# A GNN kernel on one core: the last chunk of both plain edge sums added column by column, and a ring of four row buffers in the third edge stage

**Profile.** How to read it: one execution, slowest core, us unless ns; L and a number is a source line. 1 busy time by engine, 2 the same in 40 slices (tenths; PEclk the granted TensorE clock), 3 DMA queues, 4 the chain that set the end, 5 groups by cost and what they waited for, 6 DMA issues and landing times. The chain is left out here.

```text
span 9508.2 us, 68049 instructions
## 1 busy us (share of the span) xinstructions
PE 2697.6 (28%) x14951; PEld 1890.5 (20%) x14951; DVE 4945.4 (52%) x13882; ACT 938.3 (10%) x1711; POOL 6946.8 (73%) x7263
## 2 busy tenths in 40 slices
PE   5533211001000000000199400000044666666661
PEld 4422210001000000000033100000023444444441
DVE  9999654122233333333622222222257998989884
ACT  5200000000000000000177300000010000000000
POOL 7777777767777777777577777777667777777764
PEclk9999999996555555555599755555566777777775
DMA  1244332321222222222266311111234333333321
GB/s 46 67 164 167 131 107 86 124 93 57 53 67 61 67 68 68 68 68 63 95 228 232 136 48 56 46 53 53 65 87 150 135 136 134 136 133 136 138 98 53
DMA packets 374929, 944.33 MB, mean 99 GB/s; under 512 B 149927, under 2 KB 170539, under 8 KB 347368
## 3 DMA queue, kind: packets, MB, share of 16 engines
q0 software_dynamic: 232128, 246.24, 11.3%
q1 hardware_dynamic: 69544, 354.58, 9.8%
q10 hardware_dynamic: 73088, 341.95, 9.3%
HBM read 503.59 MB, written 438.68 MB: 99 GB/s over the span
## 5 line engine op out<-in xcount | busy, mean ns | idle before, releaser
L537 POOL DMA_INDIRECT edges_rows<-table,edges_idx x3328 | 3148.4, 946 | 1020.3 <-issue 1020.0
L537 POOL DMA_INDIRECT edges_rows<-x,edges_idx x1664 | 1570.8, 944 | 531.6 <-issue 506.6
L326 POOL DMA_INDIRECT first_rows<-table,first_src x1344 | 1289.3, 959 | 409.7 <-issue 409.7
L629 DVE TENSOR_TENSOR_SCAN edges_run<-edges_keep,edges_run,edges_rows 128x64 f32 x1664 | 444.8, 336 | 1638.9 <-DMA edges_rows<-x,edges_idx 1601.1
L629 DVE TENSOR_TENSOR_SCAN edges_at<-edges_factors,edges_at 128x64 f32<-128x64 f32 x3432 | 844.2, 325 | 0.0
L457 DVE TENSOR_TENSOR_SCAN first_rows<-first_flags,first_rows 128x64 f32<-128x64 f32 x1664 | 401.4, 323 | 682.3 <-DMA first_rows<-table,first_src 379.0
L1072 DVE TENSOR_TENSOR edges_delta<-edges_rows,edges_at 128x256 f32<-128x256 f32 x26 | 11.3, 436 | 1309.1 <-DMA edges_rows<-table,edges_idx 1309.1
L1126 PE MATMUL edges_score<-edges_w_edge,edges_attr 128*128 128x32 f32 x416 | 93.9, 402 | 1999.4 <-DMA edges_attr<-in_e 1999.4
L1702 PE MATMUL edges_turned<-g_ident,edges_rows 128*128 128x128 f32 x1664 | 498.4, 390 | 475.7 <-DMA edges_rows<-table,edges_idx 377.5
L151 PE MATMUL first_count<-first_oh_lo,first_oh_hi 128*98 128x128 bf16 x3328 | 404.1, 315 | 804.0 <-DVE first_oh_lo L125 804.0
L744 PE MATMUL carry_ps<-g_ident,carry_both 128*68 128x128 f32 (+1 forms) x10 | 3.0, 422 | 2185.8 <-DVE carry_rpk L690 2185.8
(11 more groups left out here) (298 smaller groups left out, 5996.9 us busy)
## 6 DMA issues: line engine op xcount, KB each, us to landing
run_softmax<-edges_run SPq DMA_DIRECT2D x52, 2304.0 KB, 8.4
at_dst<-first_zeros ACTq DMA_DIRECT2D x26, 4224.0 KB
edges_at<-at_dst ACTq DMA_DIRECT2D x26, 4224.0 KB, 13.3
run_sum<-first_rows SPq DMA_DIRECT2D x26, 2048.0 KB, 7.5
edges_rows<-table,edges_idx POOLq DMA_INDIRECT x3328
edges_attr<-in_e ACTq DMA_DIRECT2D x26, 2048.0 KB
weight<-edges_weight ACTq DMA_DIRECT2D x26, 2048.0 KB
run_sum<-edges_run SPq DMA_DIRECT2D x26, 2048.0 KB, 7.1
```

Source lines behind the costliest of these rows:

```text
L326: pool.indirect_dma_start(out=rows[:, k, u, :], out_offset=None, in_=io["x"] if ch < RAW else dram["table0"], in_offset=bass.IndirectOffse ...
L537: pool.indirect_dma_start(out=rows[:, slot, u, 0:width], out_offset=None, in_=table, in_offset=bass.IndirectOffsetOnAxis(ap=idx[:, slot, u ...
L629: return nc.vector.tensor_tensor_scan(out=flat[:, ds(f + rw, STEP, rw)], data0=keep, data1=dflat[:, ds(df, STEP, dw)], initial=flat[:, ds( ...
```

**Old kernel.**

| what | value |
|---|---|
| median of 3 runs | 9509.34 us (9507.92 to 9510.52) |
| the profiled execution | 9510.05 us, its span 9508.2 us |
| GpSimd (POOL) busy | 6946.8 us, 73% of the span |
| VectorE (DVE) busy | 4945.4 us, 52% |
| TensorE (PE) busy | 2697.6 us, 28% |
| ScalarE (ACT) busy | 938.3 us, 10% |
| gathers of the first stage from its table | 1344, 0.959 us each, idle before them 409.7 us |
| gathers of the third stage | 1664, 0.944 us each, idle before them 531.6 us |
| stores of running sums | 26 of 2048 KB in the first stage, 26 in the third |

**Task.**

```python
# layer 0
w = inv_sqrt_out[edge_src] * inv_sqrt_in[edge_dst]
h_out = jax.ops.segment_sum(h[edge_src] * w[:, None], edge_dst, num_segments=n)
# layer 2
agg = jax.ops.segment_sum(x[src], dst, num_segments=x.shape[0])
h = (x + agg) @ W + b
```

**Change tried.** In both stages the last chunk (number 25) is no longer scanned by feature. Its 64 columns are gathered onto eight semaphores of eight columns each, and as soon as eight have landed, VectorE adds them one after the other: the column is the column before it times that column's flag, plus the gathered rows, one instruction over 128 partitions and 64 features. The chunk is stored in three pieces of 32, 24 and 8 columns. The third stage gets a ring of four row buffers, scanned in place, straight-line code in place of loops, and its whole source index (1664 columns) in one load. The helpers `gather_ring`, `scan_ring`, `add_columns` and `store_ring` serve both stages.

```diff
@@ -52,6 +52,9 @@
 LOW = 2048
 HIST = RAW + 1
 ZROWS = 4
+TAIL = 8
+TAILS = STEP // TAIL
+RING3 = 4
 BIG = 1.0e30
 LN_EPS = 1e-5
 ds = bass.ds
@@ -258,6 +261,60 @@
     step(nc.vector.reciprocal(t.factor[:, :], t.factor[:, :]))
+def gather_ring(pool, ch, ring, rows, table, src, s_rows, s_tail):
+    k = ch % ring
+    for u in range(STEP):
+        sem = s_rows[k] if ch < CHUNKS - 1 else s_tail[u // TAIL]
+        pool.indirect_dma_start(out=rows[:, k, u, :], out_offset=None, in_=table,
+                                in_offset=bass.IndirectOffsetOnAxis(ap=src[:, ch * STEP + u:ch * STEP + u + 1], axis=0)
+                                ).then_inc(sem, 16)
+def scan_ring(dve, nc, ch, ring, rows, keep, s_scan):
+    k = ch % ring
+    if ch:
+        dve.wait_ge(s_scan, ch)
+    for f in range(FEAT):
+        line = rows[:, k, :, :].rearrange("p j f -> p (j f)")[:, ds(f, STEP, FEAT)]
+        last = nc.vector.tensor_tensor_scan(out=line, data0=keep, data1=line,
+                                            initial=rows[:, (ch - 1) % ring, STEP - 1, f:f + 1] if ch else 0.0,
+                                            op0=ALU.mult, op1=ALU.add)
+    last.then_inc(s_scan, 1)
+def add_columns(dve, nc, g, ring, rows, s_scan, s_tail, s_column):
+    ch, k = CHUNKS - 1, (CHUNKS - 1) % ring
+    dve.wait_ge(s_scan, ch)
+    for u in range(STEP):
+        if u % TAIL == 0:
+            dve.wait_ge(s_tail[u // TAIL], 16 * TAIL)
+        if u:
+            dve.wait_ge(s_column, u)
+        nc.vector.scalar_tensor_tensor(out=rows[:, k, u, :], in0=rows[:, k, u - 1, :] if u else rows[:, (ch - 1) % ring, STEP - 1, :],
+                                       scalar=g["keep"][:, ch * STEP + u:ch * STEP + u + 1], in1=rows[:, k, u, :],
+                                       op0=ALU.mult, op1=ALU.add).then_inc(s_column, 1)
+def store_ring(sp, ring, rows, store, s_scan, s_column, s_out):
+    for ch in range(CHUNKS - 1):
+        sp.wait_ge(s_scan, ch + 1)
+        sp.dma_start(store[:, ch * STEP:(ch + 1) * STEP, :], rows[:, ch % ring, :, :]).then_inc(s_out[ch % ring], 16)
+    for a, b in ((0, STEP // 2), (STEP // 2, STEP - TAIL), (STEP - TAIL, STEP)):
+        sp.wait_ge(s_column, b)
+        sp.dma_start(store[:, (CHUNKS - 1) * STEP + a:(CHUNKS - 1) * STEP + b, :], rows[:, (CHUNKS - 1) % ring, a:b, :]
+                     ).then_inc(s_out[(CHUNKS - 1) % ring], 16)
+    for k in range(ring):
+        sp.wait_ge(s_out[k], 16 * (len(range(k, CHUNKS, ring)) + (2 if k == (CHUNKS - 1) % ring else 0)))
 def first_phase(nc, io, g, dram):
     with ExitStack() as stack:
         m = Memory(nc, stack, "first")
@@ -276,6 +333,7 @@
         s_scan, s_zeros, s_upto, s_total = m.sem("scanned"), m.sem("zero_filled"), m.sem("upto"), m.sem("total")
         s_rows = [m.sem(f"rows{k}") for k in range(RING)]
         s_out = [m.sem(f"out{k}") for k in range(RING)]
+        s_tail, s_column = [m.sem(f"tail{n}") for n in range(TAILS)], m.sem("columns")
         block = stack.enter_context(nc.Block())
         store = dram["run_sum"].rearrange("(p j) f -> p j f", p=P)
@@ -293,12 +351,7 @@
                 sp.wait_ge(s_table, part + 1)
                 sp.dma_start(node_view(dram["table0"])[:, blocks_of(part), :], x[:, blocks_of(part), :]).then_inc(s_store, 16)
-            for ch in range(CHUNKS):
-                sp.wait_ge(s_scan, ch + 1)
-                sp.dma_start(store[:, ch * STEP:(ch + 1) * STEP, :], rows[:, ch % RING, :, :]).then_inc(s_out[ch % RING], 16)
-            for k in range(RING):
-                sp.wait_ge(s_out[k], 16 * len(range(k, CHUNKS, RING)))
+            store_ring(sp, RING, rows, store, s_scan, s_column, s_out)
         @block.gpsimd
         def _(pool):
@@ -322,11 +375,7 @@
                     pool.wait_ge(s_out[k], 16 * (ch // RING))
                     pool.wait_ge(s_scan, ch - RING + 2)
-                for u in range(STEP):
-                    pool.indirect_dma_start(out=rows[:, k, u, :], out_offset=None,
-                                            in_=io["x"] if ch < RAW else dram["table0"],
-                                            in_offset=bass.IndirectOffsetOnAxis(ap=t.src[:, ch * STEP + u:ch * STEP + u + 1],
-                                                                                axis=0)).then_inc(s_rows[k], 16)
+                gather_ring(pool, ch, RING, rows, io["x"] if ch < RAW else dram["table0"], t.src, s_rows, s_tail)
         @block.vector
         def _(dve):
@@ -450,14 +499,8 @@
                 dve.wait_ge(s_rows[k], 16 * STEP * (ch // RING + 1))
                 if ch < RAW:
                     step(nc.vector.tensor_tensor(rows[:, k, :, :], rows[:, k, :, :], bc(t.factor[:, :], FEAT), ALU.mult))
-                if ch:
-                    dve.wait_ge(s_scan, ch)
-                for f in range(FEAT):
-                    line = rows[:, k, :, :].rearrange("p j f -> p (j f)")[:, ds(f, STEP, FEAT)]
-                    last = nc.vector.tensor_tensor_scan(out=line, data0=t.keep[:, ch % 2, :], data1=line,
-                                                        initial=rows[:, (ch - 1) % RING, STEP - 1, f:f + 1] if ch else 0.0,
-                                                        op0=ALU.mult, op1=ALU.add)
-                last.then_inc(s_scan, 1)
+                scan_ring(dve, nc, ch, RING, rows, t.keep[:, ch % 2, :], s_scan)
+            add_columns(dve, nc, g, RING, rows, s_scan, s_tail, s_column)
         @block.scalar
         def _(act):
@@ -542,75 +585,40 @@
 def sum_phase(nc, io, g, dram, tag, table, extra):
     with ExitStack() as stack:
         m = Memory(nc, stack, tag)
-        idx = m.sb("idx", [P, 2, STEP], U32)
-        rows = m.sb("rows", [P, 2, STEP, FEAT])
-        run = m.sb("run", [P, 2, STEP + 1, FEAT])
-        s_idx = [m.sem(f"idx{h}") for h in range(2)]
-        s_rows = [m.sem(f"rows{h}") for h in range(2)]
-        s_out = [m.sem(f"out{h}") for h in range(2)]
-        s_scan, s_carry, s_pass, s_keep = m.sem("scanned"), m.sem("carried"), m.sem("passed"), m.sem("keep_copied")
+        src = m.sb("src", [P, COLS], U32)
+        rows = m.sb("rows", [P, RING3, STEP, FEAT])
+        keep = m.ps("keep", [P, 2, STEP])
+        s_src, s_scan, s_keep = m.sem("src_in"), m.sem("scanned"), m.sem("keep_copied")
+        s_rows = [m.sem(f"rows{k}") for k in range(RING3)]
+        s_out = [m.sem(f"out{k}") for k in range(RING3)]
+        s_tail, s_column = [m.sem(f"tail{n}") for n in range(TAILS)], m.sem("columns")
         work = extra(nc, m, io, g, dram)
-        keep = m.ps("keep", [P, 2, STEP])
         block = stack.enter_context(nc.Block())
         store = dram["run_sum"].rearrange("(p j) f -> p j f", p=P)
-        SC = FEAT // 8
         @block.sync
         def _(sp):
-            for h in range(2):
-                sp.sem_inc(s_out[h], 16)
-                sp.dma_start(idx[:, h, :], io["src"][:, h * STEP:(h + 1) * STEP]).then_inc(s_idx[h], 16)
-            with sp.Fori(0, CHUNKS // 2) as c:
-                for h in range(2):
-                    ch = 2 * c + h
-                    sp.wait_ge(s_scan, (ch + 3) * SC)
-                    sp.dma_start(store[:, ds(ch * STEP, STEP), :], run[:, h, 1:STEP + 1, :]).then_inc(s_out[h], 16)
-                    sp.dma_start(idx[:, h, :], io["src"][:, ds((ch + 2) * STEP, STEP)]).then_inc(s_idx[h], 16)
-            for h in range(2):
-                sp.wait_ge(s_out[h], 16 + 16 * (CHUNKS // 2))
-                sp.wait_ge(s_idx[h], 16 + 16 * (CHUNKS // 2))
+            sp.dma_start(src[:, :], io["src"][:, 0:COLS]).then_inc(s_src, 16)
+            store_ring(sp, RING3, rows, store, s_scan, s_column, s_out)
         @block.gpsimd
         def _(pool):
-            with pool.Fori(0, CHUNKS // 2) as c:
-                for h in range(2):
-                    pool.wait_ge(s_idx[h], (c + 1) * 16)
-                    pool.sem_inc(s_pass, 1)
-                    pool.wait_ge(s_scan, (2 * c + h + 1) * SC)
-                    pool.sem_inc(s_pass, 1)
-                    gather_chunk(pool, nc, h, table, idx, rows, FEAT, s_rows[h])
+            pool.wait_ge(s_src, 16)
+            for ch in range(CHUNKS):
+                if ch >= RING3:
+                    pool.wait_ge(s_out[ch % RING3], 16 * (ch // RING3))
+                    pool.wait_ge(s_scan, ch - RING3 + 2)
+                gather_ring(pool, ch, RING3, rows, table, src, s_rows, s_tail)
         @block.vector
         def _(dve):
-            dve.sem_inc(s_scan, 2 * SC)
-            nc.vector.memset(run[:, 1, STEP, :], 0.0).then_inc(s_carry, 1)
-            work["dve_first"](dve)
-            with dve.Fori(0, CHUNKS // 2) as c:
-                for h in range(2):
-                    ch = 2 * c + h
-                    work["dve"](dve, ch)
-                    dve.wait_ge(s_out[h], (c + 1) * 16)
-                    dve.wait_ge(s_scan, (ch + 2) * SC)
-                    dve.wait_ge(s_carry, ch + 1)
```

(21 more changed lines are left out.)

**Predicted.** Both plain sums were taken as bound by GpSimd, issuing one gather every 1.25 us. Tail savings of 17.3 and 22.1 us, less 2 for the index and about 1 for disturbed gathers, gave 36 us: 9473 us, range 9465 to 9485.

**After the run.** Run time stayed within half a per cent, down by 0.4%.

The changed kernel took 9469.47 us (median of 6 runs, 9467.42 to 9483.97) against 9509.26 us before (6 runs): a ratio of 0.996, 95% interval [0.9949, 0.997], so 39.8 us less, between 29 and 48 by the interval. Each kernel took 2 to 3 us longer there, so a difference of that size between the two comparisons says nothing.

The account below looks back on a forecast made before the run.

Parts of the forecast that it names:

- The ring: Third stage: no gather ever waited for a free buffer, so the ring of four removes nothing from the path.
- The wide index load: Third stage's start: the first gather waits for 832 KB of indices instead of 32 KB, estimated to cost 2 us.
- the strongest case against the forecast: Additions hold up 128 gathers by 0.28 us (36 us), index load queues 20 us: about 9526 us; slower given 0.02.
- The tails: After the last landed gather, first and third stages: 23.0 and 27.8 us become about 5.7 us each.
- Eight additions: In each tail: eight dependent column additions of 128x64 at about 0.33 us with a semaphore, 2.7 us.
- the last store with the barrier: At each tail's end: storing the last 256 KB, with the barrier, takes 3 us instead of 7.4.
- The savings of 17.3 and 22.1 us: What the shorter tails of the first and third stages were forecast to save, respectively.
- The disturbed gathers: Gathers running beside the column additions: about 1 us lost to disturbance, taken off the savings.
- The sum: Both tail savings less the index wait and the disturbed gathers: 36 us saved, giving 9473 us.

Follow-up runs that it names:

- the two comparisons: Changed kernel against the kernel before, timed twice: 9469.47 against 9509.26 us first; then, alongside the follow-up experiments, 9471.67 against 9512.13 us, ratio 0.9957.

**Why the prediction was right, and where it missed.**

**The main cause.** The kernel is 40 us faster because two stages no longer end with a chunk's scans and a 2 MB store after the last gathered row: from that row to the next stage's first load (the tail) it was 23.0 and 27.8 us and is 5.7 and 5.6, together 39.5 us less. With the columns added as they land but one store of 2 MB, the kernel took 9481.8 us; with the scans and the whole store back, and the ring of four, the straight-line code and the wide index load kept, 9505.8; with all of the change 9471.7, and before it 9512.1. So the additions in place of scans are worth 24.0 us, the small last piece 10.1, and the rest of the change 6.4, with an interval that holds zero. By the tails in one profile of each kernel the three are 26.1, 8.5 and 4.9 us, the last less 1.8 us for the longer index load. The split holds for this order; additions with the old two buffers were not run.

**The ring frees nothing.** The prediction read from the gathers' idle time that no gather of the third stage had waited for a buffer, and put the ring at nothing. Right: in the kernel with the ring but with the scans and the whole store back, the gathers' idle time for which the profile shows no cause was 506.7 us against 506.6 before. The gain that rows of that kernel show is in its tail, where 64 scans in straight-line code took 15.6 us and in a loop 20.1; in the full change those scans are gone from the tail anyhow.

**The wide index load, put at 2 us.** Right in size: GpSimd's wait at the third stage's start went from 25.1 to 27.0 us, 1.9 more. That it came so close is partly luck, since the 7.4 us of a 2048 KB store, from which it was estimated, would give 2.9 us for the 800 KB more if taken by size. The load did not queue for 20 us behind the loads of the edge attributes, as the strongest case against the forecast had it: the first gather started 4.9 us after its issue, and 3.0 before the change.

**The tails.** Eight additions were put at 2.7 us, the last store with the barrier at 3 without a working, and a tail at 5.7. Measured: 2.53 us, then 3.19 in the first stage and 3.04 in the third, a tail of 5.72 and 5.57; in the first stage the two small errors cancel. The savings of 17.3 and 22.1 us became 17.27 and 22.25. The DMA issues of the changed kernel around the first stage's end show why the small store was enough (size, microseconds to landing):

```profile
run_sum<-first_rows SPq DMA_DIRECT2D x1, 768.0 KB, 3.3
run_sum<-first_rows SPq DMA_DIRECT2D x1, 256.0 KB, 2.0
```

The 768 KB of columns 32 to 55 were issued 10 us ahead of the last piece and had landed before it went out. With the whole chunk in one store it was 7.4 us from issue to the next load instead of 3.2, in the kernel with the additions as in the one before, where the first stage's last 2 MB landed after 6.2 us. The Trainium skill, on its page "SBUF — State Buffer", section "The DMA setup-cost knee", gives a transfer a fixed 2 us plus its bytes at 436 GB/s; an estimate from that is 2.6 us for 256 KB and 6.8 for 2 MB, 4.2 apart. The trace agrees on the difference, 6.2 less 2.0, and both stores landed 0.6 us sooner than the estimate.

**The disturbed gathers: the step that missed.** The prediction took off about 1 us for gathers held up by the additions, and the strongest case against it let the additions hold up 128 gathers by 0.28 us each. Nearly all gathers beside the additions took 0.94 or 0.95 us with 0.30 between, as everywhere, and the 1664 gathers of the third stage 1570.2 us, against 1570.8 before. Two of that stage's were longer, beside a burst of eight additions:

```profile
6725.83 2.53 DVE L299 SCALAR_TENSOR_TENSOR edges_rows<-edges_rows,g_keep 128x64 f32<-128x64 f32 x8 [4.53 <-DMA edges_rows<-x,edges_src]
6726.92 0.98 POOL L270 DMA_INDIRECT edges_rows<-x,edges_src  x1 [0.30 <-issue]
6728.20 0.97 POOL L270 DMA_INDIRECT edges_rows<-x,edges_src  x1 [0.30 <-issue]
```

Beside other bursts the gathers kept 0.94 us and the additions took up to 2.60 us in place of 2.53. Either way it is at most 0.1 us a burst, some tenths of a microsecond in a stage. The Trainium skill, on "SBUF — State Buffer", section "SBUF: two separate sides", says that a VectorE operation in a two-port mode locks GpSimd out of the port pair through which it writes descriptors, and that one with two SBUF inputs takes the pair only against a GpSimd operation that reads SBUF. The additions have two SBUF inputs, and the trace shows no gather held up for the 0.28 us of one.

**The sum.** Forecast were 36 us, and 39.8 and 40.5 were measured in the two comparisons. The tails less the index wait make 37.6 of the 39.5 us between the profiled spans of before (9508.2) and after (9468.7). Most of the other 2 us has a place, though no cause that was shown: the last rows were worked on 0.5 us sooner after the last gather, both stages together, and the untouched attention stages were about half a microsecond shorter each. That is less than the 2 to 3 us by which the median of one and the same kernel differs between the two comparisons.

**What to carry to other kernels.**

Where a stage is bound by a stream of transfers and ends with a barrier, look at what still has to happen after the last one has landed, and cut that to the last few pieces: a sum that can go on with the rows as they land, and a last store that is small. Whether a buffer ring is worth having is read from the idle time of the engine that fills it; if none of it is a wait for a free buffer, as in the third stage here, more buffers give nothing.

**What the hardware showed that was not expected.**

The additions take VectorE longer than the scans that they replace, and it doesn't matter: 64 chained additions of 128x64 at 0.32 us each (eight in 2.53 us) are 20 us, while 64 scans in a row took 15.6, 0.243 us each. Only eight of the additions of a stage lie on the path.

One execution of the changed kernel took 14.5 us longer than the median of its six runs, with nothing but slightly longer instructions to show for it: the 6656 gathers took 9.9 us more in all (4.4 in the attention stages, 2.9 in the third stage, 2.6 in the first). A single profiled execution can thus hide a third of a gain of 40 us.
